# Second attention of a two-layer block: its score products on row strips of TensorE

## The diff under test

a_st and a_s contract over one strip of 32 rows of the array instead of all 128: 25 rows for a_st (the negated maxima come behind the unit's own rows), 24 for a_s. qop becomes four times smaller, with four units side by side in partitions, and is not cleared any more. The products of the two kinds alternate, and a_s takes its units in another order (u ^ 2), so that neighbours in the stream stand in different strips. A block of 18 products on all 128 rows whose results nobody reads stands once in the step in which a_st begins (t is tile 0), ahead of unit 4, and one such product stands ahead of every fourth unit of the steps that have both a_st and a_s. The buffers that the last stage borrowed from qop are now of their own.

```diff
--- before.py
+++ after.py
@@ -29,7 +29,7 @@
 QUADS = UNITS // 4
 QROWS = 3 * D1
 UROWS = 32
-MROW = P - 1
+KROWS = QROWS + 1
 HALF = UNITS // 2
 
 GT = 4
@@ -223,13 +223,12 @@
 
     def add_slot(self, sb):
         n = len(self.q)
-        self.q.append(sb(f"qop{n}", [P, QUADS, 4, D], F32R))
+        self.q.append(sb(f"qop{n}", [P, QUADS, D], F32R))
         self.k.append(sb(f"kop{n}", [P, QUADS, D], F32R))
 
     def clear(self, pool, slot):
 
-        pool.memset(raw(self.k[slot][:]), 1.0)
-        pool.memset(raw(self.q[slot][:]), 0.0).then_inc(self.cleared, 1)
+        pool.memset(raw(self.k[slot][:]), 1.0).then_inc(self.cleared, 1)
 
     def load_k(self, sp, d, t, h):
         quads = slice(2 * h, 2 * h + 2)
@@ -243,7 +242,7 @@
         quads = slice(2 * h, 2 * h + 2)
         rows = d["qop"][t.slot].rearrange("(g v) r n -> v r g n", g=QUADS)
         for v in range(4):
-            dst = self.q[t.slot][v * UROWS:v * UROWS + QROWS, quads, v]
+            dst = self.q[t.slot][v * UROWS:v * UROWS + QROWS, quads]
             sp.dma_start(raw(dst), rows[v, :, quads]).then_inc(self.loaded[h][t.slot], 16)
 
 
@@ -998,6 +997,8 @@
 
         block = ctx.enter_context(nc.Block())
         LAG = 3
+        FILL = 18
+        EVERY = 4
         FIRST = Step(0, 0, 1)
 
         first_xn = vt[:, (TILES - 2) % 2].rearrange("p c u n -> p (c u n)").rearrange("p (k n) -> p k n", k=GT)
@@ -1031,6 +1032,10 @@
             rows = wdb[DUP:P]
             halves = [(lo[:, c], we_raw[:, 1, c], hi[:, c]) for c in range(DC)]
             return [halves[0], (at(rows, n.rnd), wed_raw[DUP:P, 1], at(rows, n.rnd)), halves[1]]
+
+        def opposite(u):
+
+            return u ^ 2
 
         @block.sync
         def _(sp):
@@ -1060,7 +1065,7 @@
                 if not t.inside(TILES):
                     return
                 after(sp, neg_t_ready, t, 2, h + 1)
-                sp.dma_start(raw(qop[t.slot][MROW:P, 2 * h:2 * h + 2]), neg_t[:, h]).then_inc(max_loaded[h][t.slot], 16)
+                sp.dma_start(raw(qop[t.slot][QROWS:P:UROWS, 2 * h:2 * h + 2]), neg_t[:, h]).then_inc(max_loaded[h][t.slot], 16)
 
             def load_operands(t, h):
 
@@ -1255,8 +1260,21 @@
                     if m == 1:
                         mm.then_inc(sel_done, 1)
 
+                def keep_active(count):
+
+                    for c in range(count):
+                        pe.matmul(pv_ps[:], lhsT=kop[0][:, c % QUADS, 0:P], rhs=kop[0][:, 0:2].rearrange("p g n -> p (g n)"),
+                                  start=True, stop=True)
+
+                def spare(u):
+
+                    pe.matmul(s_ps[j % 2][:, 0], lhsT=kop[v.slot][:, u // 4, 0:P],
+                              rhs=kop[v.slot][:, u // 8 * 2:u // 8 * 2 + 2].rearrange("p g n -> p (g n)"), start=True, stop=True)
+
                 for u in range(UNITS):
                     j, k = divmod(u, 2)
+                    if t.known and t.n == 0 and u == 4:
+                        keep_active(FILL)
                     if t.inside(TILES):
 
                         if u % HALF == 0:
@@ -1265,10 +1283,6 @@
                             after(pe, prob_ready, t, UNITS, u - 1)
                         else:
                             after(pe, prob_ready, t.plus(-1), UNITS, UNITS - 1 + u)
-                        for c in range(DC):
-                            mm = pe.matmul(st_ps[u % 2][:, c * D:(c + 1) * D], lhsT=kop[t.slot][:, u // 4, c * P:(c + 1) * P],
-                                           rhs=qop[t.slot][:, u // 4, u % 4], start=True, stop=True)
-                        mm.then_inc(st_done, 1)
                     if v.inside(TILES):
 
                         if u % HALF == 0:
@@ -1277,11 +1291,22 @@
                             after(pe, smax_ready, v, PAIRS, j - 1)
                         elif k == 0:
                             after(pe, smax_ready, v.plus(-1), PAIRS, PAIRS - 1 + j)
-                        for q in range(2):
-                            mm = pe.matmul(s_ps[j % 2][:, k, q * D:(q + 1) * D], lhsT=qop[v.slot][0:MROW, u // 4, u % 4, q * P:(q + 1) * P],
-                                           rhs=kop[v.slot][0:MROW, u // 4], start=True, stop=True)
-                        if k == 1:
-                            mm.then_inc(s_done, 1)
+                    if v.inside(TILES) and t.inside(TILES) and u % EVERY == 0:
+                        spare(u)
+                    for c in range(DC):
+                        if t.inside(TILES):
+                            strip = slice(u % 4 * UROWS, u % 4 * UROWS + KROWS)
+                            st = pe.matmul(st_ps[u % 2][:, c * D:(c + 1) * D], lhsT=kop[t.slot][strip, u // 4, c * P:(c + 1) * P],
+                                           rhs=qop[t.slot][strip, u // 4], start=True, stop=True, tile_position=(u % 4 * UROWS, 0))
+                        if v.inside(TILES):
+                            w = opposite(u)
+                            strip = slice(w % 4 * UROWS, w % 4 * UROWS + QROWS)
+                            sm = pe.matmul(s_ps[j % 2][:, k, c * D:(c + 1) * D], lhsT=qop[v.slot][strip, w // 4, c * P:(c + 1) * P],
+                                           rhs=kop[v.slot][strip, w // 4], start=True, stop=True, tile_position=(w % 4 * UROWS, 0))
+                    if t.inside(TILES):
+                        st.then_inc(st_done, 1)
+                    if v.inside(TILES) and k == 1:
+                        sm.then_inc(s_done, 1)
                     if u == 2:
                         turn(t, 1, lambda: after(pe, vt_ready, t))
                     if u in (1, 3):
@@ -1326,10 +1351,10 @@
 
                     if not w_.inside(TILES):
                         return
-                    src = smax[:, w_.slot, 8 * h:8 * h + 8].rearrange("p u q -> p q u")
+                    src = smax[:, w_.slot, 8 * h:8 * h + 8].rearrange("p (g v) q -> p q v g", g=2)
                     after(dve, smax_ready, w_, PAIRS, 4 * h + 4)
                     after(dve, neg_done, w_.plus(-1), 2, h + 1)
-                    dve.tensor_scalar(neg[:, h], src, -1.0, None, ALU.mult).then_inc(neg_ready, 1)
+                    dve.tensor_scalar(neg[:, h].rearrange("p q (v g) -> p q v g", g=2), src, -1.0, None, ALU.mult).then_inc(neg_ready, 1)
 
                 negated(t, 1)
                 if s.known and s.n == TILES + LAG - 1:
@@ -1344,7 +1369,7 @@
                         negated(v, 0)
                     if v.inside(TILES):
                         after(dve, s_done, v, PAIRS, j + 1)
-                        dve.tensor_reduce(smax[:, v.slot, 2 * j:2 * j + 2].rearrange("p u q -> p (u q)"),
+                        dve.tensor_reduce(smax[:, v.slot, opposite(2 * j):opposite(2 * j) + 2].rearrange("p u q -> p (u q)"),
                                           s_ps[j % 2][:].rearrange("p u (q n) -> p (u q) n", q=2), AX_X, ALU.max).then_inc(smax_ready, 1)
                     if j in (5, 6) and o.inside(TILES):
                         cols = slice((j - 5) * P, (j - 4) * P)
@@ -1758,7 +1783,7 @@
         h = sb("e_h", [P, 2, 2, 2 * P], F32)
         ht = pair("e_ht", [P, 2, 2, 2 * P])
         y = sb("e_y", [P, 2, 2, D], F32)
-        back = [raw(keep["operands"].q[0][:]).rearrange("p g v n -> p (g v) n"), sb("e_back", [P, TILES, D], F32)[:]]
+        back = [sb(f"e_back{k}", [P, TILES, D], F32) for k in range(TOP)]
 
         h_clear, back_mix = sem("e_h_clear"), sem("e_back_mix")
         xs_loaded = [sem(f"e_xs_loaded{i}") for i in range(XS)]
```

## The program it belongs to

```
def _L1_xattn_ref(q, k, v, gamma):
    h = N_HEAD                       # 8
    qh = q.reshape(B, h, dq, Lq)     # B 32, h 8, dq 8, Lq 256
    kh = k.reshape(B, h, dq, Lk)
    vh = v.reshape(B, h, dv, Lk)
    qk = jnp.einsum('bhdq,bhdl->bhql', qh, kh) * scale
    sm = jax.nn.softmax(qk, axis=-1)
    ret = jnp.einsum('bhql,bhdl->bhdq', sm, vh)
    ret = ret.reshape(B, Dv, Lq)
    return gamma * ret

x = x + jnp.tanh(g_xattn[1]) * _L1_xattn_ref(_layernorm(x, axis=-1), ctx_2048, ctx_2048, L1_xattn_gamma)
```

## Baseline

| what | before |
|---|---|
| measured time, median of 3 | 771.22 us |
| the profiled execution, its time | 770.05 us |
| its span | 768.3 us |
| PE busy in the span | 631.6 us (82%) |
| DVE busy | 499.0 us (65%) |
| ACT busy | 421.3 us (55%) |
| POOL busy | 286.8 us (37%) |
| a_st products, first and last start | 270.8 and 517.5 us |
| exponentials of the second attention (ACT) | 144.5 us in all |
| row maxima (DVE) | 154.5 us in all |

### One profiled run, no edit

One profiled execution on the slowest core, in us unless ns is written; L12 is line 12 of the kernel. 1 busy time (PEld: TensorE's weight loads), 2 busy tenths in 40 slices (PEclk: granted clock), 3 DMA queues, 4 the chain that ended last, 5 costly groups with the idle time before them and its releaser, 6 DMA issues. The chain is left out here.

```text
span 768.3 us, 16203 instructions
## 1 busy us (share of the span) xinstructions
PE 631.6 (82%) x4878; PEld 495.7 (65%) x4878; DVE 499.0 (65%) x858; ACT 421.3 (55%) x852; POOL 286.8 (37%) x383
## 2 busy tenths in 40 slices
PE   4788879999997799999999999994989239999200
PEld 3677757899886666666666666653878139999200
DVE  3878866788879677788877888755384114444233
ACT  3888843443435288778777778784642014555100
POOL 3445560332245653443334343423007710000374
PEclk9999979999998699999999999996999759999655
DMA  4444464000001543333333333200002223343254
GB/s 146 114 121 126 124 228 135 1 1 0 0 4 46 147 129 93 100 113 104 102 90 107 104 109 104 85 2 1 1 1 96 98 94 97 125 129 96 79 157 130
DMA packets 67999, 68.02 MB, mean 89 GB/s; under 512 B 10357, under 2 KB 64213, under 8 KB 67957
## 3 DMA queue, kind: packets, MB, share of 16 engines
q1 hardware_dynamic: 62724, 53.19, 23.4%
q0 software_dynamic: 5232, 14.29, 6.0%
HBM read 37.43 MB, written 29.75 MB: 87 GB/s over the span
## 5 line engine op out<-in xcount | busy, mean ns | idle before, releaser
L1347 DVE TENSOR_REDUCE a_smax<-a_s 128x4 f32<-128x1024 f32 x128 | 154.5, 1209 | 47.0 <-PE a_s L1281 46.7
L1181 ACT ACTIVATE a_prob<-a_st 128x512 f32<-128x512 f32 x256 | 144.5, 591 | 35.0 <-PE a_st L1269 33.8
L1269 PE MATMUL a_st<-qop,kop 128*128 128x256 f32 x512 | 120.7, 318 | 1.0 <-DMA qop<-a_neg_t 0.6
L1269 PEld LDWEIGHTS a_st<-qop,kop 128*128 128x128 f32 x512 | 77.2, 189 | 60.3 <-ACT a_prob L1181 44.2
L1281 PE MATMUL a_s<-kop,qop 127*128 127x256 f32 x512 | 104.9, 291 | 4.8 <-DVE a_smax L1347 2.6
L1281 PEld LDWEIGHTS a_s<-kop,qop 127*128 127x128 f32 x512 | 81.1, 197 | 6.4 <-DVE a_smax L1347 3.3
L1238 PE MATMUL a_pv<-a_prob,a_vt 128*32 128x256 f32 x1024 | 81.6, 391 | 0.7 <-ACT a_pv_sb L1166 0.7
L805 POOL TENSOR_TENSOR f_hs_lo<-f_kept,f_hs_hi 128x512 fp32r<-128x512 f32 x32 | 41.3, 1320 | 84.4 <-ACT f_hs_hi L755 84.4
L1908 POOL DMA_INDIRECT qop<-expert_rows,r_slot x16 | 15.6, 972 | 104.0 <-issue 104.0
L122 PE MATMUL f_bank<-f_xt_hi,w_hi 128*128 128x512 f32 x128 | 51.0, 399 | 1.2 <-DVE w_raw L847 0.6
L1595 POOL DMA_INDIRECT sorted_rows<-r_xn,r_slot x32 | 32.9, 1030 | 50.3 <-DVE r_slot L1698 40.9
(11 more groups left out here) (253 smaller groups left out, 1607.2 us busy)
## 6 DMA issues: line engine op xcount, KB each, us to landing
kop<-kop_rows SPq DMA_DIRECT2D x128, 48.0 KB
qop<-qop_rows SPq DMA_DIRECT2D x128, 48.0 KB
sorted_rows<-x_all SPq DMA_DIRECT2D x1, 5120.0 KB, 17.4
e_xs<-sorted_rows SPq DMA_DIRECT2D x40, 128.0 KB, 2.3
expert_rows<-e_y SPq DMA_DIRECT2D x40, 128.0 KB, 1.7
kop_rows<-k_hi SPq DMA_DIRECT2D x32, 128.0 KB, 2.3
qop_rows<-q_hi POOLq DMA_DIRECT2D x30, 128.0 KB, 2.4
x_all<-in_x SPq DMA_DIRECT2D x4, 512.0 KB, 4.9
```

Of the source, the lines that this page charges most:

```text
L1181: act.activation(prob[:, u % 8], st_ps[u % 2][:], ACT.Exp, scale=SCALE1).then_inc(prob_ready, 1)
L1269: mm = pe.matmul(st_ps[u % 2][:, c * D:(c + 1) * D], lhsT=kop[t.slot][:, u // 4, c * P:(c + 1) * P], rhs=qop[t.slot][:, u // 4, u % 4], st ...
L1347: dve.tensor_reduce(smax[:, v.slot, 2 * j:2 * j + 2].rearrange("p u q -> p (u q)"), s_ps[j % 2][:].rearrange("p u (q n) -> p (u q) n", q=2 ...
```

## On the chip

New time over old: 0.9833, so faster.

The changed kernel takes 757.45 us (median of 8 runs, 756.59 to 758.49) against 770.36 us for the kernel before beside it (768.9 to 771.63). The ratio is 0.9833, with a 95% interval of 0.982 to 0.9846: 12.9 us faster, clear of the noise, where the forecast was 30 us. The spans of the two profiled executions are 753.0 and 768.3 us.

A forecast was written before the change was run, and what follows sets the result against it. TensorE bounds the kernel before, DVE and ACT after: tiles fall from 15.4 to 13.3 us, 2.1 us times 16 is 34 us, less 2.6 to 5 us for the block, net about 30 us: 741 us, 728 to 785 (8 in 10).

The forecast's parts named there:

- the direction: Whole kernel: faster, as TensorE is the bound and neighbouring strips run side by side; chance of faster 0.67.
- that TensorE would stop being the bound: Attention tile: TensorE asks some 11 us, less than DVE's 12.4 and ACT's 12.0 us, so DVE and ACT set the end.
- The four spare products: TensorE, each tile: four spare products, priced at 0.144 us each, add 0.6 us.
- The 64 score products: TensorE, each tile: the score products' 9.2 us fall to about half if neighbouring strips run side by side.
- The rest: TensorE, each tile: a_pv and the other full products, left at 6.2 us.
- The sum: Whole stage: 2.1 us less a tile, times 16, 34 us; net about 30 us after the block.
- the tile of 13.3 us: Attention tile, spares included: DVE and ACT set the end, handshakes keep 0.9 us; 13.3 us in place of 15.4.
- the block of 18: Step where a_st begins: costs once 2.6 us at 0.144 us each, up to 5 us at half clock.
- The other side, the clock: TensorE's clock lost in the stage: 20 us a tile, over 70 us more, 845 us; chance of slower 0.27.
- The smaller qop and the last stage's own buffers: Smaller qop and separate last buffers: carry nothing of the forecast time.

## Review

### Why the prediction had the direction right and TensorE's load wrong

**The cause of the outcome.** TensorE was the bound and stayed it. The score products of the two orientations run side by side on different row strips, and that is worth 30.9 us: with the same block and the same spare products (those whose results nobody reads) in both kernels, full products take 788.3 us and strips 757.5 us. The spares and the block take back more than half of it, and from 770.4 us, 12.9 us are left. That the gain is from running side by side, and not from smaller products or from the alternating order, is shown by a kernel that differs from the changed one only in that a_s and a_st of a unit stand in the same strip. At full clock a unit that stands alone in its stream took 0.67 us, against 0.57 to 0.67 us on all 128 rows and 0.43 us in two strips; where two units followed one another alone, their eight products took 1.16 us, against 1.15 us on all 128 rows and 0.45 us in four strips. The Trainium skill says the same in "TensorE: Matmul & The Clock Gate", section "Why this matters for your kernels": a single product of 32 rows takes as long as one of 128, and what is gained is that several run at once. This trace agrees.

**Right: the direction.** TensorE was the bound before, neighbouring strips do run side by side, and the kernel got faster.

**Wrong: that TensorE would stop being the bound.** This is the step that failed. The forecast had TensorE ask some 11 us of a tile, spares included, which is less than the 12.4 us of VectorE, so that VectorE and ScalarE would end a tile at 13.3 us and the spares cost nothing. Measured by the starts of its records, TensorE took 14.0 us and waited 0.4 us, and a tile took 14.37 us. Three terms were too small:

- The four spare products, forecast at 0.144 us each and 0.6 us in all, took 0.43 us each and 1.7 us in all. The price was that of the kernel's own products of 256 columns; the diff has the spares at 512 columns (two quads of kop), and they stand between column strips and row strips. About half of the 0.43 us is columns: cut to 256 columns, a spare takes 0.32 us, and the kernel 751.4 us. The other 0.2 us is the change of shape: the same spare between products on all 128 rows takes 0.23 us. (The Trainium skill, "TensorEngine Tiling (Array Packing)", section "Key Properties", says that a change of tiling mode drains the engine; the 0.2 us agrees with it, though no trace here shows the drain itself.)
- The 64 score products, forecast to fall from 9.2 us to about half, took 5.4 us. Eight of the 16 units of a tile stand alone and fill only two strips (0.43 us each).
- The rest, left at 6.2 us, took 6.9 us. It may hold waits that the profile doesn't single out; its cause is open.

The spares are the term that was tested. Without them the kernel took 744.5 us, 13 us less, and a tile 13.34 us.

**The sum.** The forecast took 16 tiles of 15.4 us and 2.1 us from each, 34 us. The traces have a shorter first step and 14 steady tiles, which fell from 15.83 to 14.37 us, 20.5 us in all. The 13.5 us between 34 and 20.5 are most of the 16.5 us by which the forecast of 741 us missed. The first step, with the block, took 6.8 us more than before in place of 2.6 to 5 us.

**Near by luck: the tile of 13.3 us.** The kernel without spares met that forecast, and came within 3.5 us of 741 us. But the forecast was for the kernel with spares, and its reason is only half there: VectorE and ScalarE were busy 13.7 and 13.9 of 15 us, and TensorE 14.5. No engine had clearly taken over.

**Wrong too: the block of 18.** It was put at 2.6 us, up to 5 us at half clock, by the same mistake in columns. It took 6.2 us, at 0.34 us each, since most of it ran at half clock; on a clock that is high already it took 4.1 us. Its net price is smaller: in the trace without it the clock stayed at 0.50 for about 8 us longer, and the first step got only 3.1 us shorter. The median without it was 760.3 us, not clearly apart from 757.5 us.

**The other side, the clock.** The forecast named the loss of the clock as the strongest way to a slower kernel, 20 us a tile and 845 us, and expected it not to come because a_pv recurs every two units and the block raises the clock first. It did not come. But a_pv alone isn't enough: with neither block nor spares the traced execution had tiles of 20.6 us at a clock of 0.50 and took 848.8 us, close to the price that the forecast gave this way, and four executions took from 783.6 to 848.8 us. With the block alone three of four executions took 742.0 to 745.6 us, the fastest of all, and the fourth 757.0 us at a lower mean clock; with spares alone the clock came back late. What the change pays 13 us for is mostly safety, as far as so few executions can tell.

**Nothing seen from the rest.** The smaller qop and the last stage's own buffers were not tried alone. What follows the second attention took the same time within 0.4 us.

### What to carry to other kernels

Row strips pay only where neighbours in the stream stand in different strips, and they pay by the number of strips that are filled at once: eight products took 1.16 us in one strip at a time, 0.68 to 0.72 us in two and 0.45 us in four. Price work that is added to hold the clock by its columns and by where it stands, here 0.11 us for each 256 columns and 0.2 us for the change between strips and whole array, and put it on the engine that is the bound at full price before hiding any of it. Strips alone can lose the clock, so watch the granted clock in every variant before its total is read.

### What the runs showed that was not expected

- A TensorE that is busy all the time can be granted half speed. With strips and neither block nor spares it was busy 15.0 of 15 us at 0.50, and stayed there. With both orientations in the same strip it was granted 1.00 from about 279 us on, fell at about 296 us with the same block and spares that hold it otherwise, and then stayed at 0.50 to the end of the stage, with tiles of 28.2 us.
- The same program can go either way where the clock is near the edge: without block and spares, four executions took 783.6, 801.6, 848.3 and 848.8 us, with mean clocks from 0.828 to 0.731. The kernel before, and the change as made, each stay within 4 us.
- A spare product gives back part of its price. The pair of units behind it starts in all four strips at once and takes mostly 0.45 us, where a pair with no spare in front has its second unit begin 0.18 us late and takes 0.61 us. So a spare takes 0.43 us, but the four of a tile lengthen it by 1.0 us and not by 1.7.
- Two neighbouring units in four different strips can cost hardly more than one unit in two (0.45 against 0.43 us), but only where nothing stands between them in the stream. Four pairs in a tile stand so; the other eight units have a selection or a transpose between the two of a pair. What another order of the stream would bring was not tried.
